# A second query half in an idle context bank, and one context copy moved from VectorE to ScalarE

**Profiler page.** One profiled execution on the slowest core, in us unless ns is written; L12 is line 12 of the kernel. 1 busy time (PEld: TensorE's weight loads), 2 busy tenths in 40 slices (PEclk: granted clock), 3 DMA queues, 4 the chain that ended last, 5 costly groups with the idle time before them and its releaser, 6 DMA issues.

```text
span 240.8 us, 6921 instructions
## 1 busy us (share of the span) xinstructions
PE 226.4 (94%) x2440; PEld 162.5 (67%) x2460; DVE 196.5 (82%) x591; ACT 155.1 (64%) x309; POOL 116.4 (48%) x179
## 2 busy tenths in 40 slices
PE   8799999999599999999999999999989999999995
PEld 2555469946377676776775867767767888865474
DVE  3988799987669989989899898998999637368793
ACT  2667873855378778787887788878878500344660
POOL 8342776692124676647746676468472400300320
PEclk9999999999889999999999999999999999999999
DMA  6999974011121418338264173432724140000005
GB/s 227 273 384 313 184 140 90 4 44 43 35 55 48 87 32 115 80 80 98 44 131 87 34 121 65 93 88 50 124 46 90 32 58 0 3 0 1 3 1 174
DMA packets 51587, 21.53 MB, mean 89 GB/s; under 512 B 42268, under 2 KB 51304, under 8 KB 51304
## 3 DMA queue, kind: packets, MB, share of 16 engines
q1 hardware_dynamic: 50360, 20.01, 38.1%
q10 hardware_dynamic: 1200, 1.18, 1.4%
HBM read 7.55 MB, written 1.05 MB: 36 GB/s over the span
## 4 chain that ended last, share of the span: by engine, by line
PE 38%; DVE 32%; issue 12%; ACT 10%; POOL 4%; DMA 1%; ACTq 1%; DVEq 0%; POOLq 0%
PE bank L1067 12%; DVE bank L901 11%; PE bank L1360 8%; DVE pT_lo L908 6%; ACT prob L643 4%; PE bank L1175 3%; ACT pT_hi L649 3%; DVE nmax L901 3%; PE bank L1258 2%; DVE craw L916 2%; PE bank L1266 2%; POOL wo_lo L466 2%; PE bank L1285 2%; DMA X<-in_L_attn_x_dram 1%; PE bank L1229 1%
## 5 line engine op out<-in xcount | busy, mean ns | idle before, releaser
L643 ACT ACTIVATE prob<-bank,nmax 128x384 f32<-128x384 f32 (+3 forms) x120 | 57.1, 517 | 24.5 <-DVE nmax L901 24.4
L901 DVE CUSTOM_DVE_ANT_0 bank<-bank,maskneg 128x384 f32<-128x384 f32 (+3 forms) x128 | 60.6, 506 | 1.9 <-PE bank L1258 1.9
L908 DVE TENSOR_TENSOR pT_lo<-bank,pT_hi 128x512 f16<-128x512 f32 x72 | 49.1, 681 | 9.9 <-ACT pT_hi L649 9.9
L649 ACT CAST pT_hi<-bank 128x512 f16<-128x512 f32 x72 | 42.9, 595 | 5.2 <-PE bank L1266 5.0
L1266 PE MATMUL bank<-ident,prob 128*128 128x128 f32 x288 | 45.9, 282 | 0.1
L1285 PEld LDWEIGHTS bank<-lat,pT_hi 128*128 128x128 f16 x288 | 26.8, 96 | 21.9 <-DVE pT_lo L908 16.5
L1285 PE MATMUL bank<-lat,pT_hi 128*128 128x65 bf16 x288 | 34.4, 194 | 3.8 <-DVE pT_lo L908 3.1
L478 POOL TENSOR_TENSOR cst<-craw,rsum 128x256 f32<-128x256 f32 x30 | 18.4, 612 | 38.2 <-DVE rsum L921 38.2
L1258 PE MATMUL bank<-latT_lo,wqo 128*128 128x384 bf16 (+3 forms) x128 | 34.4, 302 | 0.9
L1286 PE MATMUL bank<-lat,pT_hi 128*128 128x64 bf16 x288 | 34.3, 196 | 0.0
L1287 PE MATMUL bank<-lat,pT_lo 128*128 128x65 bf16 x288 | 34.0, 193 | 0.0
(11 more groups left out here) (192 smaller groups left out, 502.3 us busy)
## 6 DMA issues: line engine op xcount, KB each, us to landing
wqo<-stage SPq DMA_DIRECT2D x64, 64.0 KB, 2.0
wqo<-in_L_attn_W_o_dram SPq DMA_DIRECT2D x2, 1024.0 KB, 6.5
wqo<-in_L_attn_W_q_dram SPq DMA_DIRECT2D x1, 2048.0 KB, 13.1
out_dram<-X SPq DMA_DIRECT2D x8, 128.0 KB, 1.8
X<-in_L_attn_x_dram ACTq DMA_DIRECT2D x1, 512.0 KB, 6.4
cT<-in_L_attn_W_uk_dram SPq DMA_DIRECT2D x1, 512.0 KB, 15.1
cT<-in_L_attn_W_uv_dram SPq DMA_DIRECT2D x1, 512.0 KB, 10.2
cT<-in_L_ffn_w_dram SPq DMA_DIRECT2D x1, 384.0 KB, 4.6
```

Of the source, the lines that this page charges most:

```text
L643: last = nc.scalar.activation(far_prob[:, cols] if u == AFAR else prob[:, u % 2, cols], score_bank(r, j)[:, cols], ACT.Exp, bias=nmax[:, u ...
L649: nc.scalar.copy(pT_hi[:, j % 2, :], bank[3 + j % 2][:, :]).then_inc(pThi_ready, 1)
L901: last = nc.vector.tensor_tensor_reduce(out=src[:, at:at + P * (q + 1)], in0=src[:, at:at + P * (q + 1)], in1=maskneg[:, SEQ - P * (q + 1) ...
L908: nc.vector.tensor_tensor(pT_lo[:, j % 2, :], bank[3 + j % 2][:, :], pT_hi[:, j % 2, :], ALU.subtract).then_inc(pTlo_ready, 1)
```

**Old kernel.**

- time, median of 3: 241.26 us (241.16 to 242.54)
- the profiled execution: its time, its span: 242.55 us, 240.8 us
- TensorE busy: 226.4 us (94%)
- VectorE busy: 196.5 us (82%)
- ScalarE busy: 155.1 us (64%)
- GpSimd busy: 116.4 us (48%)
- chain that ended last: PE 38%, DVE 32%, issue 12%, ACT 10%, POOL 4%

**Computes.**

```python
latents = x @ W_down.T
keys = latents @ W_uk.T
values = latents @ W_uv.T
q = (x @ W_q.T).reshape(b, s, h, dh).transpose(0, 2, 1, 3)
...
scores = jnp.einsum('bhqd,bhkd->bhqk', q, k) / jnp.sqrt(jnp.float32(dh))
scores = jnp.where(causal, scores, -jnp.inf)
attn = jax.nn.softmax(scores, axis=-1)
ctx = jnp.einsum('bhqk,bhkd->bhqd', attn, v)
return ctx.transpose(0, 2, 1, 3).reshape(b, s, h * dh) @ W_o.T
```

**Change tried.**

- The second token half of pair 1's queries is made in bank 6 in one go, ahead of the loop. Before, it was made in bank 7, four products ahead of the loop, after the wait for the split of the first half, and two in step 1. The first context in bank 6 (unit 2 of pair 0) now waits until that half has been copied out.
- ScalarE's and VectorE's splits of pair 1's first half are moved from just before step 0 into step 0, behind the exponent and the row maximum, and ScalarE's copy of the second half from step 2 to step 1.
- The context sums of block 1 are copied to `craw` by ScalarE, between the exponent and the rounding of the step, and no longer by VectorE. VectorE keeps block 0. The semaphore `ctx_free` becomes one for each block.
- The register loops of ScalarE and TensorE over groups of three pairs are written out.

```diff
-    FIRST_QUERY_BANK = [4, 0]
+    FIRST_QUERY_BANK = {(0, 0): 4, (0, 1): 0, (1, 1): 6}
...
+        def query_bank(i, t):
+
+            return bank[FIRST_QUERY_BANK.get((i, t), QUERY_BANK)]
...
             def split_second_queries(i):
                 pool.wait_ge(u_moved[1], i * 64)
                 pool.wait_ge(u_taken, i)
+                pool.wait_ge(u_lo, i * 2 + 1)
...
+            def take_context(i, side, b):
+
+                act.wait_ge(clo_ready, i * (2 * B) + (side * B + 1 + b))
+                act.wait_ge(ctx_ps, i * (2 * B) + (side * B + b + 1))
+                nc.scalar.copy(craw[:, b, :, :], bank[5 + b][:, 0:SB * (LAT + 1)].rearrange("p (q l) -> p q l", q=SB)).then_inc(ctx_free[b], 1)
...
-            def attention_step(i, r, j):
+            def attention_step(i, j):
                 if not beyond(i, j + 3):
-                    exponent(i, r, j + 3)
+                    exponent(i, j + 3)
                 if j == 7 and not beyond(i + 2, 0):
                     split_queries(i + 2, 0)
-                if j == 2 and not beyond(i + 1, 0):
+                if i == 0 and j == 0:
+                    split_queries(1, 0)
+                if j == (2 if i else 1) and not beyond(i + 1, 0):
                     take_queries(i + 1)
+                if j in TAKEN_AT and TAKEN_AT[j][1] == 1:
+                    take_context(i, *TAKEN_AT[j])
                 if not beyond(i, j + 2) and (j + 2) % UNITS != AFAR:
                     split(i, j + 2)
...
             def invert_sums(i, side):
 
-                dve.wait_ge(ctx_free, i * (2 * B) + (side * B + 2 * B))
+                for b in range(B):
+                    dve.wait_ge(ctx_free[b], i * 2 + side + 1)
                 nc.vector.reciprocal(rsum[:, :, :], craw[:, :, :, LAT]).then_inc(rsum_ready, B)
...
             def attention_step(i, j):
-                if j in TAKEN_AT:
+                if j in TAKEN_AT and TAKEN_AT[j][1] == 0:
                     take_context(i, *TAKEN_AT[j])
                 if not beyond(i, j + 1) and (j + 1) % UNITS != AFAR:
                     split(i, j + 1)
                 if not beyond(i, j + 4):
                     row_max(i, j + 4)
+                if i == 0 and j == 0:
+                    split_queries(1, 0)
...
             row_max(0, 3)
-            split_queries(1, 0)
             attention_step(0, 0)
...
             def piece_of_queries(i, j):
 
                 ahead, t, first, until = QUERY_PIECES[j]
-                if beyond(i + ahead, 0):
+                if beyond(i + ahead, 0) or (i + ahead, t) == (1, 1):
                     return
                 if first == 0 and t == 0:
                     pe.wait_ge(u_taken, i + 1)
+                    pe.wait_ge(u_lo, (i + 1) * 2 + 1)
...
             def context(i, j):
                 unit = j % HU
+                if i == 0 and j == 2:
+                    pe.wait_ge(u_taken, 1)
...
             scores(0, 3)
             pe.wait_ge(lat_ready, 1)
+            queries(1, 1)
             pe.wait_ge(m_lo, 4)
-            pe.wait_ge(u_lo, 3)
-            queries(1, 1, 0, 4)
-            attention_step(0, 0, 0)
-            with pe.Fori(0, NP // TURN) as turn:
-                for r in range(TURN):
-                    for j in range(1, UNITS + 1):
-                        attention_step(turn * TURN + r, r, j)
-            for i in range(NP // TURN * TURN, NP - 1):
+            attention_step(0, 0)
+            for i in range(NP - 1):
                 for j in range(1, UNITS + 1):
-                    attention_step(i, i, j)
+                    attention_step(i, j)
```

More of the change, by code:

```diff
@@ L273, in bass_macaron_moe_mla_moe @@
         rsum_ready = sem("rsum_ready")
-        ctx_free = sem("ctx_free")
+        ctx_free = [sem(f"ctx_free{b}") for b in range(B)]
         cst_ready = sem("cst_ready")
@@ L312, in turned, with score_bank @@
             return sum(k % UNITS != AFAR for k in range(j + 1))
-        def score_bank(r, j):
-            return bank[(r + j) % TURN]
+        def score_bank(i, j):
+            return bank[(i * UNITS + j) % TURN]
+        def query_bank(i, t):
+            return bank[FIRST_QUERY_BANK.get((i, t), QUERY_BANK)]
         def beyond(i, j):
-            return isinstance(i, int) and i * UNITS + j >= NP * UNITS
+            return i * UNITS + j >= NP * UNITS
         @block.sync
@@ L476, in divide_context @@
                     pool.wait_ge(rsum_ready, i * (2 * B) + (side * B + b + 1))
-                    pool.wait_ge(ctx_free, i * (2 * B) + (side * B + B + b + 1))
+                    pool.wait_ge(ctx_free[b], i * 2 + side + 1)
                     nc.gpsimd.tensor_tensor(cst[:, b, :, :], craw[:, b, :, 0:LAT],
@@ L623, in take_queries, with exponent @@
                 act.wait_ge(u_ps, i * 2 + 2)
-                nc.scalar.copy(u_raw[:, :], bank[QUERY_BANK][:, :]).then_inc(u_taken, 1)
+                nc.scalar.copy(u_raw[:, :], query_bank(i, 1)[:, :]).then_inc(u_taken, 1)
             def split_queries(i, t):
-                if not (isinstance(i, int) and i == 0):
+                if i > 0:
                     act.wait_ge(u_moved[t], i * 64)
-                if not (isinstance(i, int) and i < 2):
+                if i > 1:
                     act.wait_ge(u_lo, i * 2)
                 act.wait_ge(u_ps, i * 2 + (t + 1))
-                nc.scalar.copy(stage[:, 0, tokens(t)], bank[FIRST_QUERY_BANK[t] if isinstance(i, int) and i == 0 else QUERY_BANK][:, :]).then_inc(u_hi, 1)
-            def exponent(i, r, j):
+                nc.scalar.copy(stage[:, 0, tokens(t)], query_bank(i, t)[:, :]).then_inc(u_hi, 1)
+            def take_context(i, side, b):
+                act.wait_ge(clo_ready, i * (2 * B) + (side * B + 1 + b))
+                act.wait_ge(ctx_ps, i * (2 * B) + (side * B + b + 1))
+                nc.scalar.copy(craw[:, b, :, :], bank[5 + b][:, 0:SB * (LAT + 1)].rearrange("p (q l) -> p q l", q=SB)).then_inc(ctx_free[b], 1)
+            def exponent(i, j):
                 u = j % UNITS
@@ L642, in exponent @@
                     cols = slice(at, at + P * (q + 1))
-                    last = nc.scalar.activation(far_prob[:, cols] if u == AFAR else prob[:, u % 2, cols], score_bank(r, j)[:, cols], ACT.Exp,
+                    last = nc.scalar.activation(far_prob[:, cols] if u == AFAR else prob[:, u % 2, cols], score_bank(i, j)[:, cols], ACT.Exp,
                                                 bias=nmax[:, u, n:n + 1], scale=-1.0)
@@ L675, in _ @@
             split_fold(2)
-            exponent(0, 0, 0)
-            exponent(0, 0, 1)
+            exponent(0, 0)
+            exponent(0, 1)
             split_fold(3)
             split(0, 0)
-            exponent(0, 0, 2)
-            split_queries(1, 0)
-            attention_step(0, 0, 0)
-            with act.Fori(0, NP // TURN) as turn:
-                for r in range(TURN):
-                    for j in range(1, UNITS + 1):
-                        attention_step(turn * TURN + r, r, j)
-            for i in range(NP // TURN * TURN, NP - 1):
+            exponent(0, 2)
+            attention_step(0, 0)
+            for i in range(NP - 1):
                 for j in range(1, UNITS + 1):
-                    attention_step(i, i, j)
+                    attention_step(i, j)
             for j in range(1, UNITS - 2):
-                attention_step(NP - 1, NP - 1, j)
+                attention_step(NP - 1, j)
             def split_last_context(b):
-                act.wait_ge(ctx_free, (H - 1) * B + B + b + 1)
+                act.wait_ge(ctx_free[b], H)
                 nc.scalar.copy(c_hi[:, NP - 1, SB * b:SB * (b + 1), LAT:2 * LAT], cst[:, b, :, :]).then_inc(chi_last, 1)
@@ L847, in ffn @@
                                                            op0=ALU.mult, op1=ALU.mult).then_inc(shift_ready, 1)
-            nc.vector.memset(rsum[:, :, :], 0.0).then_inc(ctx_free, B)
             nc.vector.memset(cst[:, :, :, :], 0.0).then_inc(clo_ready, B)
@@ L889, in split_queries @@
                 dve.wait_ge(u_hi, i * 2 + (t + 1))
-                nc.vector.tensor_tensor(stage[:, 1, tokens(t)], bank[FIRST_QUERY_BANK[t] if isinstance(i, int) and i == 0 else QUERY_BANK][:, :], stage[:, 0, tokens(t)],
+                nc.vector.tensor_tensor(stage[:, 1, tokens(t)], query_bank(i, t)[:, :], stage[:, 0, tokens(t)],
                                         ALU.subtract).then_inc(u_lo, 1)
@@ L915, in take_context @@
                 dve.wait_ge(ctx_ps, i * (2 * B) + (side * B + b + 1))
-                nc.vector.tensor_copy(craw[:, b, :, :], src).then_inc(ctx_free, 1)
+                nc.vector.tensor_copy(craw[:, b, :, :], src).then_inc(ctx_free[b], 1)
             def invert_sums(i, side):
-                dve.wait_ge(ctx_free, i * (2 * B) + (side * B + 2 * B))
+                for b in range(B):
+                    dve.wait_ge(ctx_free[b], i * 2 + side + 1)
                 nc.vector.reciprocal(rsum[:, :, :], craw[:, :, :, LAT]).then_inc(rsum_ready, B)
@@ L930, in normalise_last @@
```

(38 more changed lines are left out.)

**Predicted.** The prediction took TensorE's wait for VectorE's split to bound the start and VectorE the steady loop. From 241.3 us it took 2.2 us for the start and 2.5 us for the copies: about 236.6 us, range 233.8 to 239.8 us.

**Outcome.** The kernel now needs 2.2% more time.

The changed kernel takes 247.34 us (246.89 to 247.93), the kernel before 241.21 us beside it: ratio 1.0218, 95% interval 1.0179 to 1.0257. It is slower, where 236.6 us was forecast. The profiled spans are 245.1 us after and 240.8 us before, 4.3 us apart. In 25 later executions the kernel before had a median of 242.66 us. They fall into three groups by the mean granted clock of TensorE: ten at 0.999 to 1.00 with spans of 239.5 to 240.5 us, twelve at 0.992 to 0.993 with 240.8 to 241.2 us, and three at 0.986 with 242.2 us. So I set profiled spans of the same mean clock (0.993) side by side, and say so where the clock differs. Three of the four executions behind the 241.21 us have times of the first group (241.15 to 241.26 us), while the changed kernel's four spans are all 245.0 to 245.1 us at 0.992 to 0.993.

The account below looks back on a forecast made before the run.

Parts of the forecast that it names:

- VectorE sets the pace, so 15 copies off it are worth 2 to 3 us: Attention loop: VectorE limits the pace, so losing 15 copies of 423 ns gains 2 to 3 us in all.
- ScalarE idles 15.9 us for row maxima: Steady loop, 100 to 180 us: ScalarE's idle time, set against only 5.6 us of VectorE waiting for ScalarE.
- The size of the copy on ScalarE: Attention loop: ScalarE takes each moved copy in an estimated 0.4 us, under the 597 ns of its 512-column copy.
- Bank 6 saves 2 to 2.5 us at the start: Loop start: TensorE's 2.9 us wait and about 1 us of slow clock go, less about 1.5 us of other work.
- The sum: Whole kernel: 241.3 us less 2.2 us at the start and 2.5 us in the loop, about 236.6 us.
- The pairs written out cost nothing: Register loops over pairs: writing them out should cost nothing, as VectorE's program is written out already.
- The prediction's strongest way to the other side, 245 us: Loop: copy awaits context products, delaying pT_hi and reciprocal, 0.35 us net lost each; start gains 1.5 us; slower: 0.06.

**Why the prediction was wrong.**

Measured 247.34 us against 241.21 us before, forecast 236.6 us. The main cause is the copy of block 1's context sums given to ScalarE: with that copy alone put back on VectorE the profiled span fell from 245.1 to 241.6 us (the time from 247.34 to 243.96 us), 3.5 us of the 4.3 us that the changed kernel's span is longer. The rest is 0.6 to 0.7 us from the start, which lost time where a gain was forecast, and 0.1 to 0.2 us from the written-out loops.

**"VectorE sets the pace, so 15 copies off it are worth 2 to 3 us": this step failed.** A gain of 2.5 us was forecast, and 3.5 us were lost. The prediction saw that the copy would stand ahead of the rounding that VectorE awaits, and took off about 0.25 of the 0.42 us of a copy for it. But it took averages (VectorE busy 74.14 of 80 us, ScalarE 64.11) for the state of the steps in which the copies stand. There are two such steps in a pair, and in each a rounding of ScalarE is what VectorE needs for its next split. Here is the second head's, before, first ScalarE, then VectorE (start, length, operation):

```profile
114.25 0.84 ACT L643 ACTIVATE prob<-bank,nmax 128x384 f32<-128x384 f32 x2 [0.49 <-DVE nmax L901]
114.97 0.59 ACT L649 CAST pT_hi<-bank 128x512 f16<-128x512 f32 x1
```
```profile
114.07 0.42 DVE L916 COPY craw<-bank 128x260 f32<-128x260 f32 x1
114.41 0.69 DVE L901 CUSTOM_DVE_ANT_0 bank<-bank,maskneg 128x512 f32<-128x512 f32 x1
...
115.02 0.20 DVE L921 RECIPROCAL rsum<-craw 128x8 f32<-128x8 f32 x1
115.59 0.69 DVE L908 TENSOR_TENSOR pT_lo<-bank,pT_hi 128x512 f16<-128x512 f32 x1 [0.38 <-ACT pT_hi L649]
```

VectorE idles 0.38 us for `pT_hi`, with the copy still among its work. Taking the copy away there brings this split no earlier: it only lengthens the idle time. The same step in the changed kernel:

```profile
116.12 0.84 ACT L654 ACTIVATE prob<-bank,nmax 128x384 f32<-128x384 f32 x2 [0.48 <-DVE nmax L910]
116.85 0.38 ACT L644 COPY craw<-bank 128x260 f32<-128x260 f32 x1
117.11 0.61 ACT L660 CAST pT_hi<-bank 128x512 f16<-128x512 f32 x1
```
```profile
116.60 0.14 DVE L910 DVE_READ_ACCUMULATOR2_ANT nmax<- 128x1 f32 x1
117.36 0.20 DVE L931 RECIPROCAL rsum<-craw 128x8 f32<-128x8 f32 x1 [0.62 <-ACT craw L644]
117.75 0.69 DVE L917 TENSOR_TENSOR pT_lo<-bank,pT_hi 128x512 f16<-128x512 f32 x1 [0.19 <-ACT pT_hi L660]
```

From ScalarE's exponent to its rounding it is 0.72 us before and 0.99 us after: the copy puts 0.27 us between them, and the next split of VectorE comes 0.28 us later. VectorE idles 0.62 us ahead of the reciprocal, which needs the copied sums, and 0.19 us more behind it. At the first head VectorE had no such idle time and did gain 0.34 us, but lost 0.48 us in the next step, for the reciprocal and for `pT_hi`. Together it is 0.46 to 0.47 us lost a pair, repeated until the last.

**"ScalarE idles 15.9 us for row maxima": true of 100 to 180 us, and the wrong idle time to count.** It lies ahead of the exponents; the copy stands between the exponent and the rounding, where ScalarE has no idle time (0.0 us ahead of its 46 roundings). The groups of the trace before had said so. With the copy moved behind the rounding and the reciprocal a step later, the loss in pairs 1 to 6 went from 0.47 us a pair to a gain of 0.06 us: the order of copy, rounding and reciprocal is what the loss came from. No run separates the two moves. The gain of 0.2 to 0.35 us a pair that I expected of it did not appear; VectorE waited 7.5 us for `pT_hi` in 80 us, and TensorE 2.9 us for the copy. That kernel ended at a span of 243.6 us, since it lost another 1.5 us near the end; its trace has two new waits of VectorE for GpSimd's division there, 0.72 and 0.71 us, and GpSimd starts late because the reciprocal does.

**The size of the copy on ScalarE was right**: 0.376 us against an estimate of 0.4 us. The Trainium skill, page "VectorE: DVE Perf Modes", section on the TRN2 errata, has a table for copies out of PSUM; for 260 columns it works out at an estimate of 0.40 us on VectorE and 0.36 us on ScalarE. The trace has 0.42 and 0.38 us, so it agrees within 7%. What a copy takes was not the question, but where it stands. On VectorE a copy's bar of 0.42 us overlaps the next one: the next instruction starts 0.34 us after it, so by this estimate the 15 copies could have given at most 5.1 us, not 6.3 us.

**"Bank 6 saves 2 to 2.5 us at the start": right on the wait that goes, wrong on the one that comes.** The products of the second query half did follow at once, and VectorE's fourth split of the loop came 3.65 us earlier. But soon behind them TensorE needed the transpose of pair 0's far probabilities, which SyncE issues behind the four moves of pair 1's first query half. It was issued at 66.53 us, as late as before (66.45 us). TensorE waited 2.6 us, and then the granted clock fell to its lower level for 3.4 us, as it had before behind the old wait. The prediction named banks, VectorE and ScalarE, but not the transfer queue, and counted the slow clock as saved; it only moved. The forecast for this part was a gain of 2.2 us, and 0.6 to 0.7 us of span were lost. With the transpose issued ahead of the moves, the wait and the slow stretch were gone in the profiled execution, a lead of 3.6 us held at the fifth split, and the kernel took 243.35 us, 4.0 us less. With the copy also back on VectorE it took 239.39 us, against 242.66 us for the kernel before, ratio 0.9878 (0.9840 to 0.9917).

The Trainium skill, page "Perfetto Trace Analysis", section "Summary: the profiler window per engine type", says that the bar of a DMA issued by SyncE leaves out the movement of the data. The trace agrees: the transpose's bar in SyncE's queue is 1.24 us long, and its data is there 3.06 us after its start.

```profile
66.53 1.24 SPq L371 DMA_TRANSPOSE xn<-xn  x1
```

**The sum took 1 us of slow clock off a time that had none.** It starts from 241.3 us, the median of 241.16, 241.26 and 242.54 us. Among 25 later executions only those with a mean clock of 0.999 or more have times as low as the first two; the trace with the slow stretch is that of a 242.55 us execution. With the start mended and the copy on VectorE the span was 237.5 us, about 2 us under the 239.5 to 239.8 us that the kernel before mostly has without a slow stretch, and 3.3 us under the 240.8 us that it has with one. So against the time that the sum began with, the price of 2.2 us for the start was about right had the transfer been seen, but partly by luck, as it held about 1 us for a slow clock that wasn't in it. Of the 10.7 us between the forecast and the 247.34 us, the copy makes about 6.0 (2.5 forecast as a gain, 3.5 lost), the start about 2.9 (2.2 and 0.6 to 0.7), the loops 0.1 to 0.2, and about 1.3 come from the slow stretch that all four executions of the changed kernel have and the base time hasn't; these are differences of spans, and 0.3 us are left.

**"The pairs written out cost nothing": right within the noise.** With nothing else changed the ratio was 1.0004 (0.9968 to 1.0040), which leaves room for up to about 1 us; the span was 0.2 us longer.

**The prediction's strongest way to the other side, 245 us, had the loop right and the start wrong.** It had the mechanism, `pT_hi` and the reciprocal held up, at 0.35 us lost for each of 15 copies; it was about 0.23 us (3.5 us over 15). It held that the copy would wait for the context products; none of the 15 copies has idle time of ScalarE ahead of it. It also took the start for a gain of 1.5 us. Given this, a chance of 0.06 for slower was far too small: what cost the time could be read in the trace before, as the 0.38 us of VectorE's idle time for `pT_hi` and the issue time of the far transpose, 66.45 us.

**What to carry to other kernels.**

Before moving work from a busy engine to one that idles more, look at the very step: which engine waits for which there, and whether the moved work stands ahead of something that the relieved engine needs. Idle time counts only where the work would be put; here 15.9 us of ScalarE's lay one instruction too early, ahead of the exponent. When TensorE is freed of a wait, follow what it needs next as far as the lead reaches, transfers and the order in their issue queue included: a transfer that was in time for the slow kernel is the next wait of the fast one.

**What the runs showed of the hardware.**

A fall of the clock is a cost of its own that can follow a hole in TensorE's work. Busy time by stretch of the kernel before, around the stretch of 66 to 68 us; TensorE's busy time is the first figure behind the comma, the granted clock the third from the end:

```profile
62.00:64.00 2.00, 0.45 (x3) 0.24 (x4) 1.35 (x5) 1.52 (x4) 0.00 (x0) 1.00 0.06 15
64.00:66.00 2.00, 2.00 (x19) 1.45 (x18) 0.72 (x2) 0.00 (x0) 0.00 (x0) 0.69 0.37 88
...
68.00:70.00 2.00, 1.95 (x23) 1.55 (x23) 1.38 (x6) 1.18 (x3) 0.00 (x0) 0.96 0.51 95
```

After the hole of 60.6 to 63.6 us before, and after the one that ends at 69.6 us in the changed kernel, the granted clock was at its lower level, 1.2 GHz, for 3.4 us: before, 0.69, 0.50 and 0.96 in the three windows of 2 us from 64 us on make 1.24 + 2 + 0.16 us, and 0.57 and 0.58 from 70 us on make 1.72 + 1.68 us in the changed kernel.

Among 25 executions of the unchanged kernel the spans differ by steps of about 1.3 us (about 239.6, 240.9 and 242.2 us), at mean granted clocks of 1.00, 0.993 and 0.986, from which I read that one such stretch costs about 1.3 us, against 4.3 us for the whole change. Ten of these 25 had no slow stretch, though the program was the same; only one of them was traced, with its slow stretch, so why the clock fell in some and not in others stays open. With the hole closed, nine of ten executions had a mean clock of 0.999 or 1.00, and one had 0.993.
